# Local attention: issuing each head group's scores one step ahead of its value product, with waits per head

**Profiler page.** The page is one execution under the profiler, slowest core; times in us unless marked ns, Lnnn a source line. Parts: engine busy times, 40 slices in busy tenths (PEclk is TensorE's granted clock), DMA queues, the critical chain, the costliest instruction groups (busy, mean ns, idle before and its releaser), DMA issues.

```text
span 3906.3 us, 37811 instructions; the slowest of 8 cores (3879.7 to 3906.3 us)
## 1 busy us (share of the span) xinstructions
PE 2678.2 (69%) x13488; PEld 1306.1 (33%) x13488; DVE 1585.9 (41%) x2248; ACT 886.1 (23%) x1287; POOL 336.9 (9%) x633
## 2 busy tenths in 40 slices
PE   0334534534354343299999999966499999999864
PEld 0122222222222232144444444422244444444322
DVE  0042354154335525344444444356344444444266
ACT  0111110110110010034333333400134333343200
POOL 2000000000000000211111111100211111111100
PEclk9956655755575565599999999988699999999987
DMA  8102000200200010464444445321744444435311
GB/s 134 1 6 27 6 6 11 22 6 11 27 1 11 6 16 11 70 113 76 76 80 72 84 68 87 65 49 43 130 86 76 76 80 72 84 68 87 65 37 44
DMA packets 140069, 204.36 MB, mean 52 GB/s; under 512 B 50160, under 2 KB 50672, under 8 KB 139888
## 3 DMA queue, kind: packets, MB, share of 16 engines
q0 software_dynamic: 90576, 164.44, 25.1%
q1 hardware_dynamic: 16032, 37.38, 4.3%
q10 hardware_dynamic: 33280, 0.13, 0.5%
HBM read 349.51 MB, written 16.79 MB: 94 GB/s over the span
## 4 chain that ended last, share of the span: by engine, by line
PE 46%; DVE 7%; DMA 3%; issue 2%; ACT 0%; POOL 0%; DVEq 0%; SPq 0%; ACTq 0%; POOLq 0%
PE p_i L768 45%; DMA xrel<-x_scratch 2%; DVE y L900 1%; DVE stat L894 1%; DVE stat L902 1%; PE p_y L858 1%; DMA ring<-w 1%; DVE ct L898 1%; DMA xrb<-x_scratch 1%; DVE y L914 1%; DVE y L926 1%; DVE y L916 1%; DVE y L929 1%; DMA ring<-wo 0%; DVE y L877 0%
## 5 line engine op out<-in xcount | busy, mean ns | idle before, releaser
L768 PE MATMUL p_i<-xTg,ring 128*128 128x512 bf16 x8192 | 1772.2, 380 | 24.5 <-DMA ring<-w 24.5
L815 DVE COPY_PREDICATED acc<-eq,gelu 128x512 bf16<-128x512 uint8 x1024 | 711.5, 695 | 1077.2 <-ACT gelu L805 1077.1
L768 PEld LDWEIGHTS p_i<-xTg,ring 128*128 128x128 bf16 x8192 | 802.3, 98 | 993.9 <-issue 30.1
L805 ACT ACTIVATE gelu<-p_i,b1cols 128x512 bf16<-128x512 f32 x1024 | 703.4, 687 | 1060.6 <-PE p_i L768 1058.8
L750 POOL DMA_DIRECT2D ring<-w x512 | 274.7, 595 | 1321.8 <-PE p_i L768 1314.0
L858 PE MATMUL p_y<-ring,acc 128*128 128x512 bf16 x1024 | 253.3, 414 | 135.3 <-DVE y L877 107.8
L472 PE MATMUL p_trb<-identb,prob 128*128 128x128 bf16 x768 | 102.1, 303 | 346.9 <-ACT prob L460 249.5
L460 ACT ACTIVATE prob<-scf 128x1536 bf16<-128x1536 f32 x64 | 94.8, 1482 | 507.5 <-DVE scf L452 507.5
L858 PEld LDWEIGHTS p_y<-ring,acc 128*128 128x128 bf16 x1024 | 106.3, 105 | 282.3 <-issue 182.1
L472 PEld LDWEIGHTS p_trb<-identb,prob 128*128 128x128 bf16 x768 | 71.6, 133 | 377.1 <-issue 377.1
L310 PE MATMUL p_tra<-identb,xc 128*128 128x128 bf16 x144 | 18.2, 306 | 240.3 <-ACT xc L304 229.9
(11 more groups left out here) (71 smaller groups left out, 1387.0 us busy)
## 6 DMA issues: line engine op xcount, KB each, us to landing
ring<-w POOLq DMA_DIRECT2D x512, 256.0 KB, 7.6
ring<-wo POOLq DMA_DIRECT2D x64, 256.0 KB, 6.9
stream<-x_ext SPq DMA_DIRECT2D x18, 512.0 KB, 19.8
x_scratch<-stream SPq DMA_DIRECT2D x16, 512.0 KB, 2.6
xrel<-x_scratch SPq DMA_DIRECT2D x16, 512.0 KB, 4.3
out<-ct SPq DMA_DIRECT2D x16, 512.0 KB, 2.9
wab<-w_attn POOLq DMA_DIRECT2D x24, 256.0 KB, 37.5
xrb<-x_scratch POOLq DMA_DIRECT2D x16, 256.0 KB, 5.1
```

Source lines behind the costliest of these rows:

```text
L768: last = eng.matmul(bank[:], t_ring[:, s2 * 1024 + icl * 128: s2 * 1024 + (icl + 1) * 128], t_xTg[:, kc * 1024 + ps2 * 512: kc * 1024 + (p ...
L805: e.activation(gbuf, bank[:], AF.Gelu, bias=t_b1c[:, icg * 8 + eix: icg * 8 + eix + 1]),
L815: e.copy_predicated(accsl, eqbuf[:, ps2 * 512:(ps2 + 1) * 512], gbuf), waits=sw)
```

**Starting point.**

| | before |
|---|---|
| time, median of 3 runs | 3908.03 us (3900.19 to 3910.88) |
| the profiled execution's own time, and its span | 3907.94 us, 3906.3 us |
| TensorE matmul, busy | 2678.2 us (69%) |
| VectorE, busy | 1585.9 us (41%) |
| ScalarE, busy | 886.1 us (23%) |
| exponentials, from the first to the last start | 204.3 to 1532.5 us |
| granted TensorE clock from 400 to 1560 us (1 is full speed) | 0.60 |

**Computes.**

```python
qkv = x @ W_attn + b_attn                        # q, k, v in 16 heads
scores = einsum('bhtd,bhsd->bhts', q, k) / sqrt(64)
scores = where(causal & (j >= i - 256), scores, -inf)
attn = softmax(scores)
x = layernorm(x + einsum('bhts,bhsd->bhtd', attn, v) @ W_proj + b_proj)
inter = sum_e (expert_idx == e) * gelu(x @ W1[e] + b1[e])
x = layernorm(x + ffn_layernorm(inter @ Wo + bo + x))
```

**Change tried.** The loop over four groups becomes a loop of five steps. Step `s` issues the scores, masks and exponential of group `s`, and then the transposes, value matmuls and copies of group `s - 1`. The sum of `prob` moves from ahead of the transposes' copies to behind the copy to `attn_out`. The score matmuls are cut into one piece for each head, which waits for that head's own mask addition of the group before; each mask addition waits for its own head's matmuls. The buffers and the instructions that compute are the same.

```diff
--- before.py
+++ after.py
...
-            for G in range(4):
-                g2 = G % 2
-
-                def mk_sc(eng, G=G, tq=tq, ti=ti):
-                    last = None
+            for s in range(5):
+                if s < 4:
+                    G = s
+                    g2 = G % 2
+                    for hloc in range(4):
+                        def mk_sc(eng, G=G, tq=tq, ti=ti, hloc=hloc):
+                            last = None
+                            h = G * 4 + hloc
+                            fc, r0 = h // 2, (h % 2) * 64
+                            for kr in range(3):
+                                ks = (tq - 2 + kr) % NSL
+                                last = eng.matmul(
+                                    p_sc4[hloc][:, kr * 128:(kr + 1) * 128],
+                                    t_q4[r0:r0 + 64, fc * 512 + ti * 128:
+                                         fc * 512 + (ti + 1) * 128],
+                                    t_kring[r0:r0 + 64,
+                                            ks * C + fc * 128: ks * C + (fc + 1) * 128],
+                                    start=True, stop=True)
+                            return last
+                        sw = []
+                        if G == 0 and tq == (2 if ch == 0 else tiles[0]):
+                            sw.append(tok_qev[(ch, NKC - 1)])
+                        pmk = (tt, G - 1, hloc) if G >= 1 else (tt - 1, 3, hloc)
+                        if pmk in tok_mask_h:
+                            sw.append(tok_mask_h[pmk])
+                        tok_scg_h[(tt, G, hloc)] = S("tensor", mk_sc, waits=sw)
+                    tok_scg[(tt, G)] = tok_scg_h[(tt, G, 3)]
+
+                    for hloc in range(4):
+                        mwh = [tok_scg_h[(tt, G, hloc)]]
+                        if hloc == 0:
+                            mwh += [w_setup, w_gsetup]
+                            if G >= 1:
+                                mwh.append(tok_exp[(tt, G - 1)])
+                            elif tt >= 1:
+                                mwh.append(tok_exp[(tt - 1, 3)])
+                        tok_mask_h[(tt, G, hloc)] = S(
+                            "vector", lambda e, hloc=hloc, mvar=mvar:
+                            e.tensor_tensor(
+                                t_scf[:, hloc * W3:(hloc + 1) * W3],
+                                p_sc4[hloc][:, 0:W3],
+                                t_masks[:, mvar * W3:(mvar + 1) * W3], op=ALU.add),
+                            waits=mwh)
+                    tok_mask[(tt, G)] = tok_mask_h[(tt, G, 3)]
+
+                    pbuf = t_prob[:, g2 * 4 * W3:(g2 + 1) * 4 * W3]
+                    pk = (tt, G - 2) if G >= 2 else (tt - 1, G + 2)
+                    ew = [tok_mask[(tt, G)]]
+                    if pk in tok_red:
+                        ew += [tok_red[pk], tok_ptpe[pk + (1,)]]
+                    tok_exp[(tt, G)] = S("scalar", lambda e, pbuf=pbuf: e.activation(
+                        pbuf, t_scf[:], AF.Exp), waits=ew)
+
+                if s >= 1:
+                    G = s - 1
+                    g2 = G % 2
+                    pbuf = t_prob[:, g2 * 4 * W3:(g2 + 1) * 4 * W3]
+                    for sub in range(2):
+                        def mk_pt(eng, pbuf=pbuf, sub=sub):
+                            last = None
+                            for hl in range(2):
+                                for kr in range(3):
+                                    last = eng.transpose(
+                                        p_trb[:, (hl * 3 + kr) * 128:
+                                              (hl * 3 + kr + 1) * 128],
+                                        pbuf[:, (2 * sub + hl) * W3 + kr * 128:
+                                             (2 * sub + hl) * W3 + (kr + 1) * 128],
+                                        t_identb[:])
+                            return last
+                        tok_ptpe[(tt, G, sub)] = S("tensor", mk_pt,
+                                                   waits=[tok_exp[(tt, G)], trb_ev[1]])
...
+                        tok_ptev[(tt, G, sub)] = S("vector",
+                                                   lambda e, ptdst=ptdst: e.tensor_copy(
+                                                       ptdst, p_trb[:, 0:768]), waits=ew)
+                        trb_ev[1] = tok_ptev[(tt, G, sub)]
+
                     for hloc in range(4):
...
+                        tok_av[(tt, G, hloc)] = S("tensor", mk_av, waits=aw)
+
+                    tok_aoev[(tt, G)] = S("vector", lambda e, G=G: e.tensor_copy(
+                        t_ao[:, G * 256:(G + 1) * 256],
+                        p_misc[:, (G % 2) * 256:(G % 2 + 1) * 256]),
+                        waits=[tok_av[(tt, G, 3)]])
+
+                    tok_red[(tt, G)] = S("vector", lambda e, G=G, pbuf=pbuf:
+                        e.reduce_sum(
+                            t_den[:, G * 4:(G + 1) * 4].rearrange("p h -> p h ()"),
+                            pbuf.rearrange("p (h j) -> p h j", h=4), axis=AX.X),
+                        waits=[tok_exp[(tt, G)]])
...
-                sw = [tok_qev[(ch, NKC - 1)]]
-                if G >= 1:
-                    sw.append(tok_mask[(tt, G - 1)])
-                elif tt >= 1:
-                    sw.append(tok_mask[(tt - 1, 3)])
-                tok_scg[(tt, G)] = S("tensor", mk_sc, waits=sw)
-
-                mw = [tok_scg[(tt, G)], w_setup, w_gsetup]
-                if G == 0 and tt >= 1:
-                    mw.append(tok_exp[(tt - 1, 3)])
-                pbuf = t_prob[:, g2 * 4 * W3:(g2 + 1) * 4 * W3]
-                pk = (tt, G - 2) if G >= 2 else (tt - 1, G + 2)
-                for hloc in range(4):
-                    mwh = list(mw) if hloc == 0 else []
-                    tok_mask[(tt, G)] = S("vector", lambda e, hloc=hloc, mvar=mvar:
-                        e.tensor_tensor(
-                            t_scf[:, hloc * W3:(hloc + 1) * W3],
-                            p_sc4[hloc][:, 0:W3],
-                            t_masks[:, mvar * W3:(mvar + 1) * W3], op=ALU.add),
-                        waits=mwh + ([tok_exp[(tt, G - 1)]] if hloc == 0 and G >= 1 else []))
-                ew = [tok_mask[(tt, G)]]
-                if pk in tok_red:
-                    ew += [tok_red[pk], tok_ptpe[pk + (1,)]]
-                tok_exp[(tt, G)] = S("scalar", lambda e, pbuf=pbuf: e.activation(
-                    pbuf, t_scf[:], AF.Exp), waits=ew)
-                tok_red[(tt, G)] = S("vector", lambda e, G=G, pbuf=pbuf: e.reduce_sum(
-                    t_den[:, G * 4:(G + 1) * 4].rearrange("p h -> p h ()"),
-                    pbuf.rearrange("p (h j) -> p h j", h=4), axis=AX.X),
-                    waits=[tok_exp[(tt, G)]])
-
...
```

More of the change, by code:

```diff
@@ L257, in build_program @@
     tok_scg = {}
+    tok_scg_h = {}
     tok_mask = {}
+    tok_mask_h = {}
     tok_exp = {}
@@ L419, in build_program @@
             mvar = tt if tt < 2 else 2
-            for G in range(4):
-                g2 = G % 2
-                def mk_sc(eng, G=G, tq=tq, ti=ti):
-                    last = None
+            for s in range(5):
[66 more added lines that the diff above has]
+                                                   waits=[tok_exp[(tt, G)], trb_ev[1]])
+                        ptdst = t_probT[:, g2 * 4 * W3 + sub * 768:
+                                        g2 * 4 * W3 + (sub + 1) * 768]
+                        ew = [tok_ptpe[(tt, G, sub)]]
+                        ak = ((tt, G - 2, 2 * sub + 1) if G >= 2
+                              else (tt - 1, G + 2, 2 * sub + 1))
+                        if ak in tok_av:
+                            ew.append(tok_av[ak])
+                        tok_ptev[(tt, G, sub)] = S("vector",
+                                                   lambda e, ptdst=ptdst: e.tensor_copy(
+                                                       ptdst, p_trb[:, 0:768]), waits=ew)
+                        trb_ev[1] = tok_ptev[(tt, G, sub)]
@@ L425, in mk_sc @@
                     for hloc in range(4):
                         h = G * 4 + hloc
[L427 to L435, removed]
@@ L436, in mk_sc @@
-                    return last
-                sw = [tok_qev[(ch, NKC - 1)]]
-                if G >= 1:
-                    sw.append(tok_mask[(tt, G - 1)])
-                elif tt >= 1:
-                    sw.append(tok_mask[(tt - 1, 3)])
-                tok_scg[(tt, G)] = S("tensor", mk_sc, waits=sw)
-                mw = [tok_scg[(tt, G)], w_setup, w_gsetup]
-                if G == 0 and tt >= 1:
-                    mw.append(tok_exp[(tt - 1, 3)])
-                pbuf = t_prob[:, g2 * 4 * W3:(g2 + 1) * 4 * W3]
@@ L467, in build_program @@
[L467 to L470, removed]
-                            for kr in range(3):
[L472 to L516, removed]
+                        sub = hloc // 2
+                        def mk_av(eng, g2=g2, hloc=hloc, h=h, G=G, tq=tq):
+                            last = None
```

(18 more changed lines are left out.)

**Forecast.** No engine full; VectorE walks each attention group's chain and idles for the exponential. Tiles of 3.6, three steps of 6.8 and 5.0 us make 29.0 us, not 35.5: 3908 - 104 = 3804 us, 8 in 10 between 3775 and 3845.

**After the run.** Run time went down by 2.9%.

The changed kernel takes 3799.13 us, the kernel before, timed beside it, 3909.64 us (medians of 10 executions each): a ratio of 0.971, 95% interval 0.969 to 0.973, or 104 to 120 us faster. The profiled execution's slowest core has a span of 3796.1 us.

A forecast was written before the change was run, and what follows sets the result against it.

The forecast's parts named there:

- The bound: Attention groups: no engine is full; VectorE walks nearly all of each group's chain, idle 1.68 us for the exponential.
- The sum: Attention tiles: 35.5 us becomes 29.0 us, saving 6.5 us a tile, 104 us in 16 tiles.
- middle step: VectorE's masks, copies, waits and sum in one loop step, three a tile: about 6.8 us, where a group took 8.96 us.
- The price of the waits: Waits per head in the attention groups should cost little; a copy with an already met wait begins without a gap.
- the wait of 0.35 us for the next scores: VectorE's idle time before a group's masks, 0.35 us; expected to go because the scores are ready early.
- The way to the other side: K, V and Q products: TensorE's clock stays at the lower level, 194 us more, 3998 us; chance of slower 0.03.

**Why the prediction was right.**

**The bound.** It was said that VectorE walks the chain of each group and stands idle for the exponential, and that no engine is full. Right: in the first tile of the kernel before, VectorE, the busiest, works 20.46 of 35.52 us. And this is the main cause of the gain: in the new order the next group's exponential runs while VectorE copies and sums the group before. In the kernel before, the sum of `prob` waited 110.6 us for the exponential; in the changed kernel it waits 0.0 us, and the masks wait 27.5 us. The cleanest evidence is the exponential run twice: it adds 100.5 us to the groups in the old order (1.6 us in each of 64 groups) and 25.2 us in the new one (1.6 us in each of 16 tiles). So three exponentials in four no longer lie on the path; the first of each tile still does.

**The sum.** The forecast was a middle step of 6.8 us in place of 8.96, a tile of 29.0 us in place of 35.5, and 104 us in all. Measured on core 0: 6.76 us, 28.95 us in place of 35.52, and 106.7 us over the 16 tiles. Of the 2.2 us of a middle step, 1.68 us are the wait for the exponential and 0.35 us the wait for the next scores; the small rest, under 0.2 us, is that instructions now follow one another, with starts that overlap a little, where a wait stood between them.

**The price of the waits.** That waits per head would cost little was right. The new order with the old, coarse waits takes 3792 to 3804 us, the same as with the fine ones (3799 us), and the groups' stretch is 464.6 us against 463.9 us. The Trainium skill, VectorE: DVE Perf Modes, section "The DRAIN you can't avoid", reports that a semaphore after each of a row of copies costs nothing over one after the last. The trace here agrees: four masks take 1.95 us before the change, and 1.94 or 1.95 us with a wait and a signal each.

**What the finer waits and the sum's new place are worth.** The prediction counted the wait of 0.35 us for the next scores as removed by the order. It could also be removed by the waits: with those alone in the old order the groups' stretch falls by 16.1 us (570.6 to 554.5 us). In the new order they add nothing, since the scores already run beside the sum (in the changed kernel's first tile the third group's from 210.42 us on, the sum from 210.94 to 212.68 us). The move of the sum behind the copies is worth 2.9 us of the groups' stretch; with it undone the kernel took 3783.9 and 3794.5 us, no more than the changed kernel's 3799 us.

**The way to the other side.** The prediction's way to a slower kernel was a lower TensorE clock in all K, V and Q products, which it put at 194 us and at twice that then, 3998 us in all. It did not come. On core 0 the V products take 67.9 us and the wide Q products 45.8 us in either kernel, and the wide K products 67.5 us before and 70.1 us after; with the narrower ones it is 206.0 and 207.9 us in all. The granted clock in the first tile's groups is 0.50 before and 0.54 after, close to the lower of the clock's two levels both times; VectorE's waits for TensorE's transposes and value products, 1.05 and 0.73 us, are unchanged, so the clock has no part in what a middle step gained. Nor did the experts give anything back: from the last reciprocal to the end it is 2359.7 us before and 2356.6 us after.

**What is left.** The measured 110.5 us are 6 us over the forecast of 104 us, which lies at the lower edge of the measured interval, 104 to 120 us. 2.7 us of it are in the groups; the rest is spread over stretches that vary by more than that from core to core, and is not settled.

**What to carry to other kernels.**

Where a chain goes through several engines whose queues run in order, look for the engine that walks most of its links, and read what it waits for within one period. If the longest wait is for another engine's step, issue the next item's input to that step ahead of this item's remaining work. Here that needed no finer waits and no buffer beyond those that the kernel already had, but it does use the second `prob`: the next exponential writes one while this group's transposes and sum read the other. A step lost 2.2 of 8.96 us. Running the suspected step twice is a cheap way to see whether it lies on the path. The Trainium skill, Perfetto Trace Analysis, section "Optimization Strategy", says that a repeating gap on the engine that should be saturated can mean too few buffers; here a repeating gap of 1.68 us on an engine far from saturated went by order alone in three groups of four, with one `scf` as before, while the gaps of 1.05 and 0.73 us stayed, and whether more buffers close those was not tried.

**What was not expected.**

The stretch between two chunks, in which TensorE waits for x (21.89 us ahead of the first transposes on one core, 14.71 us on another), moves the time of a kernel by more than the finer waits or the place of the sum: with the new order and the old waits, attention took 1196 to 1223 us on the eight cores. In the kernel before, SyncE issues a chunk's loads of x at 333.52 us and the first cast of them begins at 352.57 us, so some 19 us of the stretch pass between the two; whether issuing these loads earlier would shorten it was not tried. Differences of 10 us between these kernels are therefore read from the groups' stretch, not from the whole.
